# Two layers of attention and mixture-of-experts: the last two phases made one, h kept turned, semaphores cleared a phase later

## The edit

It has five parts.

1. `end_phase` only keeps the list of the phase's semaphores. The second barrier goes; POOL clears them early in the next phase: behind its counters (`route_counters`) in the two routing phases, behind its first gathers in `experts` of layer 0, behind its memsets in `attention1`. At the very end of the program the clear and the barrier stay.
2. In `attention1`, `layer_norm` writes h into a ring of three tiles `hrow`, and `h_out` writes the turned h into `Hn[:, b]`, where the rows of h stood. `layer_norm(b)` waits, from b = 3, until tile b-3 has been turned and its store to `token_rows` has landed.
3. So `turn_shared` with DVE's copy goes, and in the shared expert all 15 `turn`s with ACT's 15 copies: `up` reads the turned h straight from `Hn`.
4. `shared_expert` becomes a class whose parts are called inside the block of `experts` of layer 1, ahead of the slots. PE's turn(0) and turn(1) of the slots stand before down(14) of the shared expert; DVE's first weight copies and row copies stand before its last add of the shared expert. The expert's weight pieces, turned rows and result tiles lie in `Hn`, in tiles that the shared expert has finished with.
5. In both layers DVE's start of `experts` is reordered: weight copies first, row copies behind them.

```diff
         def end_phase():
-            nc.clear_and_free_semaphores(phase_sems)
+            c["retired"] = list(phase_sems)
             phase_sems.clear()
-            nc.all_engine_barrier()
...
-        shared_expert(nc, sem, alloc, c, moe1, routing, weights, shared, out)
-        end_phase()
-        experts(nc, sem, alloc, c, moe1, routing, weights, out)
-        end_phase()
+        experts(nc, sem, alloc, c, moe1, routing, weights, out, shared=shared)
+        nc.clear_and_free_semaphores(phase_sems)
+        nc.all_engine_barrier()
...
-                pool.tensor_scalar(c["Hn"][:, b], c["X"][:, b], rs[:], nm[:], ALU.mult, ALU.add).then_inc(h_ready, 1)
+                if b >= 3:
+                    pool.wait_ge(hT_done, b - 2)
+                    pool.wait_ge(c["hn_stored"][1][b % 3], 16 * (b // 3))
+                pool.tensor_scalar(hrow[b % 3][:], c["X"][:, b], rs[:], nm[:], ALU.mult, ALU.add).then_inc(h_ready, 1)
...
                 act.wait_ge(hT_done, b + 1)
-                if b >= 1:
-                    act.wait_ge(lg_done, b)
-                act.activation(hT[:].rearrange("p c t -> p (c t)"), IN[:, 0:D], ACT.Copy).then_inc(hT_ready, 1)
+                act.activation(c["Hn"][:, b], IN[:, 0:D], ACT.Copy).then_inc(hT_ready, 1)
...
-                    last = pe.matmul(HB[f % 4][:, 0:P], w1[:, i, f * P:(f + 1) * P], xT[n % 2][:, i],
+                    last = pe.matmul(HB[f % 4][:, 0:P], w1[:, i, f * P:(f + 1) * P], c["Hn"][:, S0 + n, i * P:(i + 1) * P],
...
-                if n + 2 < N:
-                    turn(n + 2)
+                if n == N - 1:
+                    ahead_of_last()
                 down(n)
...
+            def turn_first():
+                if first:
+                    pe.wait_ge(first.share_ready, 1)
+                turn(0, 0, 0)
+                turn(1, 1, 0)
+            if first:
+                first.tensor(pe, turn_first)
+            else:
+                turn_first()
             pe.wait_ge(weights["loaded"], 32 * E)
             up(0, 0, 0)
+            if first:
+                pe.wait_ge(first.y_added, first.N)
             paired(pe, n_slots, slot)
...
+            def bring_first():
+                if first:
+                    dve.wait_ge(first.hid_done, FC * (first.N - 1))
+                dve.wait_ge(weights["loaded"], 32 * E)
+                dve.wait_ge(weights["b2_loaded"], 16)
+                bring_w1(0, 0)
+                if NP == 1:
+                    bring_w1(1, 1)
+                if first:
+                    dve.wait_ge(first.hid_done, FC * first.N)
+                in_out(0, 0)
+                in_out(1, 1)
+            if first:
+                first.vector(dve, bring_first)
+            else:
+                bring_first()
+            if NP == 2:
+                bring_w1(1, 1)
             paired(dve, n_slots, slot)
```

More of the change, by code:

```diff
@@ L99, in build @@
         c["late_loaded"] = nc.alloc_semaphore("late_loaded")
-        c["hn_stored"] = [nc.alloc_semaphore(f"hn_stored{layer}") for layer in range(2)]
+        c["hn_stored"] = [[nc.alloc_semaphore(f"hn_stored{layer}_{i}") for i in range(n)] for layer, n in ((0, 1), (1, 3))]
         moe0 = Moe(0, 14, 512, a["L0_ffn_w1"], a["L0_ffn_w2"], a["L0_ffn_b2"], ACT.Gelu)
@@ L1154, in turn_h @@
                 for i in range(DC):
-                    last = pe.transpose(IN[:, i * P:(i + 1) * P], c["Hn"][:, b, i * P:(i + 1) * P], c["ident"][:])
+                    last = pe.transpose(IN[:, i * P:(i + 1) * P], hrow[b % 3][:, i * P:(i + 1) * P], c["ident"][:])
                 last.then_inc(hT_done, 1)
[L1158 to L1162, removed]
             def up_shared(first, end):
                 if first == 0:
-                    pe.wait_ge(hx_ready, 1)
+                    pe.wait_ge(hT_ready, 1)
                     pe.wait_ge(shared["loaded"], 16 * 3)
@@ L1193, in logits @@
                 for i in range(DC):
-                    last = pe.matmul(Y[:, 0:E], hT[:, i], wr[:, i], start=(i == 0), stop=(i == DC - 1))
+                    last = pe.matmul(Y[:, 0:E], c["Hn"][:, b, i * P:(i + 1) * P], wr[:, i], start=(i == 0), stop=(i == DC - 1))
                 last.then_inc(lg_done, 1)
@@ L1743, in gather_first @@
     pool.wait_ge(made, 4)
-    pool.wait_ge(c["hn_stored"][moe.layer], 16 * B)
+    stored = c["hn_stored"][moe.layer]
+    for i, sem in enumerate(stored):
+        pool.wait_ge(sem, 16 * ((B + len(stored) - 1 - i) // len(stored)))
     for n in range(2):
@@ L1859, in _, with __init__ @@
             slot_rows(dve, routing, r, T, inverted, made)
-def shared_expert(nc, sem, alloc, c, moe, routing, weights, shared, out):
-    FC, N, S, S0 = moe.FC, B - SHARED_EARLY, moe.slots, SHARED_EARLY
-    w1, w2 = shared["w1"], shared["w2"]
-    with ExitStack() as stack:
-        sb = alloc(stack)
-        two = range(2)
-        xT = [sb(f"xT{i}", [P, DC, P]) for i in two]
-        hid = [sb(f"hid{i}", [P, FC, P]) for i in two]
+class SharedExpert:
+    def __init__(self, nc, sem, sb, c, moe, routing, weights, shared, out, bank, hid):
+        FC, N, S, S0 = moe.FC, B - SHARED_EARLY, moe.slots, SHARED_EARLY
+        w1, w2 = shared["w1"], shared["w2"]
         warm = sb("warm", [P, 1])
@@ L1909, in _, with tensor @@
             gather_first(pool, c, routing, moe, weights, made)
-        @block.tensor
-        def _(pe):
-            def turn(n):
-                if n >= 1:
-                    pe.wait_ge(xT_ready, n)
-                for i in range(DC):
-                    last = pe.transpose(T[:, i * P:(i + 1) * P], c["Hn"][:, S0 + n, i * P:(i + 1) * P], c["ident"][:])
-                last.then_inc(xT_done, 1)
+        def tensor(pe, ahead_of_last):
             def up(n):
-                pe.wait_ge(xT_ready, n + 1)
                 for f in range(FC):
@@ L1936, in down @@
                 last.then_inc(y_done, 1)
-            turn(0)
-            turn(1)
             pe.wait_ge(shared["loaded"], 16 * 3)
@@ L2035, in experts @@
             sums_got, biased = [sem(f"sums_got{i}") for i in two], sem("biased")
+        first = shared and SharedExpert(nc, sem, sb, c, moe, routing, weights, shared, out, bank, hid)
         block = stack.enter_context(nc.Block(no_gpsimd_drain=True))
@@ L2039, in _ @@
         def _(sp):
+            if first:
+                first.sync(sp)
             if late is not None:
@@ L2067, in get_sums @@
                     ).then_inc(sums_got[n % 2], 16)
+            if first:
+                first.gpsimd(pool)
             for n in range(2, AHEAD):
                 gather(n)
+            if not first:
+                nc.clear_and_free_semaphores(c["retired"])
             if out is not None:
```

101 lines of the change are left out of this document (43 added, 58 removed).

## What the kernel has to compute

```python
x = x + attention(layernorm(x), ctx, bias0, mask0)    # 16 heads, layer 0
x = x + moe0(layernorm(x))      # moe0 adds its own input too: clip(h + two of 14 experts, hidden 512)
x = x + attention(layernorm(x), ctx, mask1)           # layer 1
h = layernorm(x)
shared = gelu(h @ Wfc_s + bfc_s) @ Wproj_s + bproj_s  # hidden 1024, every row
probs, chosen = top_k(softmax(h @ Wr), 2)             # 2 of 8 experts, hidden 1024
routed = sum(gate[:, e] * (gelu(h @ Wfc[e] + bfc[e]) @ Wproj[e] + bproj[e]) for e in chosen)
x = x + shared + routed
```

## Where the time went without the edit

| | |
|---|---|
| median of 3 runs | 975.86 us (975.44 to 976.85) |
| profiled execution | 974.42 us, span 972.5 us |
| mean granted clock of PE | 0.982 |
| PE busy | 922.1 us, 95% of the span |
| DVE, ACT, POOL busy | 511.5, 501.7, 436.8 us |

### Its profile

How to read it: one execution, slowest core, us unless ns; L and a number is a source line. 1 busy time by engine, 2 the same in 40 slices (tenths; PEclk the granted TensorE clock), 3 DMA queues, 4 the chain that set the end, 5 groups by cost and what they waited for, 6 DMA issues and landing times. The chain is left out here.

```text
span 972.5 us, 25476 instructions
## 1 busy us (share of the span) xinstructions
PE 922.1 (95%) x7420; PEld 830.1 (85%) x7421; DVE 511.5 (53%) x2152; ACT 501.7 (52%) x1425; POOL 436.8 (45%) x570
## 2 busy tenths in 40 slices
PE   5999999798999999789999899998999999999996
PEld 4788888697999999668878799997999999999996
DVE  3988988563444344279999553321333333333331
ACT  3877778233434343289999553332434334334332
POOL 5778885103555554535664420001244434434433
PEclk9999999899999999889999999999999999999999
DMA  8776674742222222353321299001111111111110
GB/s 263 236 229 202 185 240 149 286 137 93 70 70 70 71 69 65 127 168 88 91 62 44 69 376 341 18 28 33 34 59 53 51 56 46 47 53 54 50 33 1
DMA packets 98569, 107.36 MB, mean 110 GB/s; under 512 B 9858, under 2 KB 83992, under 8 KB 98234
## 3 DMA queue, kind: packets, MB, share of 16 engines
q1 hardware_dynamic: 88160, 80.76, 25.7%
q0 software_dynamic: 9936, 25.32, 8.7%
q10 hardware_dynamic: 394, 0.31, 0.1%
HBM read 86.68 MB, written 21.50 MB: 111 GB/s over the span
## 5 line engine op out<-in xcount | busy, mean ns | idle before, releaser
L2104 PEld LDWEIGHTS experts_bank<-xT,wp 128*128 128x128 f32 x1968 | 235.6, 194 | 8.4 <-issue 4.3
L2104 PE MATMUL experts_bank<-xT,wp 128*128 128x128 f32 x1968 | 236.3, 277 | 3.8 <-issue 2.0
L2146 ACT ACTIVATE Hn<-experts_bank,vecT 128x128 f32<-128x128 f32 x312 | 114.5, 367 | 167.5 <-PE experts_bank L2104 146.3
L1737 POOL DMA_INDIRECT rows<-token_rows,src x84 | 82.6, 984 | 179.9 <-DVE dst L1732 108.1
L2114 PE MATMUL experts_bank<-w,Hn 128*128 x624 | 142.6, 382 | 0.0
L2163 DVE COPY wp<-w 128x1024 f32 x123 | 90.4, 735 | 96.4 <-PE experts_bank L2104 95.5
L2114 PEld LDWEIGHTS experts_bank<-w,Hn 128*128 128x128 f32 x624 | 115.5, 190 | 15.8
L2146 ACT ACTIVATE hid<-experts_bank,vecT 128x128 f32<-128x128 f32 x180 | 66.0, 367 | 101.5 <-PE experts_bank L2104 92.0
L2114 PE MATMUL experts_bank<-w,hid 128*128 x360 | 85.0, 379 | 0.0
L2057 POOL DMA_INDIRECT out_dram<-yb,dst x39 | 41.2, 1056 | 90.2 <-DVE yb L2186 90.2
L1286 ACT ACTIVATE E<-U,mn 128x128 f32<-128x128 f32 x256 | 79.6, 392 | 2.2 <-DVE mn L1368 2.2
(11 more groups left out here) (286 smaller groups left out, 1569.6 us busy)
## 6 DMA issues: line engine op xcount, KB each, us to landing
w<-in_fside_Bx16xSxS_dram SPq DMA_DIRECT2D x32, 512.0 KB, 4.9
w<-in_L_ffn_w_dram SPq DMA_DIRECT2D x28, 512.0 KB, 6.4
w<-in_L_ffn_Wfc_dram SPq DMA_DIRECT2D x8, 1024.0 KB, 13.8
w<-in_L_ffn_Wproj_dram SPq DMA_DIRECT2D x8, 1024.0 KB, 12.7
token_rows<-Hn SPq DMA_DIRECT2D x32, 128.0 KB, 4.6
y<-token_outputs SPq DMA_DIRECT2D x16, 256.0 KB, 3.2
ctx<-in_ctx_dram SPq DMA_DIRECT2D x26, 128.0 KB, 4.5
keys_values<-WT SPq DMA_DIRECT2D x12, 256.0 KB, 2.0
```

What stands on the lines that cost most here:

```text
L1737: pool.indirect_dma_start(out=weights["rows"][:, n % 2], out_offset=None, in_=c["hn"], in_offset=bass.IndirectOffsetOnAxis(ap=routing["src ...
L2104: last = pe.matmul(HB[f % 4][:, 0:P], piece[:, i, (f % CF) * P:(f % CF + 1) * P], xT[par][:, i], start=(i == 0), stop=(i == DC - 1))
L2146: act.activation(hid[par][:, f], HB[f % 4][:, 0:P], moe.act, bias=bias).then_inc(hid_ready, 1)
```

## On the chip

| | before | after |
|---|---|---|
| median | 976.36 us (975.44 to 976.91, 4 runs) | 962.88 us (961.55 to 965.25, 4 runs) |
| profiled execution, span | 974.42, 972.5 us | 961.55, 959.6 us |
| mean granted clock of PE | 0.982 | 0.988 |
| PE busy | 922.1 us | 914.1 us |

The granted clock is TensorE's clock as a share of full speed: 1.00 is 2.4 GHz, 0.50 is 1.2 GHz.

A forecast was written before the change was run, and what follows sets the result against it. PE's own work and its rests were taken as the bound. 5.69 + 2.86 + 2.7 - 0.1 - 0.1 + 0.2 - 1.7 = 9.55 us gained, so a median of 966.4 us, range 963.5 to 969.6.

The forecast's parts named there:

- The seam of shared expert and slots: Between shared expert and layer 1's slots: turns moved ahead, up(0) and up(1) follow directly, 13.27 to 7.58, gain 5.69 us.
- cover: At up(0) of layer 1's slots: DVE's preparation takes 2.5 to 3.2 us, hidden under PE's 4.0, 0.8 or more spare.
- The turns: In the shared expert's dense stretch: 13 turns of 0.22 us each go from PE's path, gain 2.86 us.
- The four barriers: Second barrier at four seams, priced at its own length: 1.0 + 0.4 + 0.5 + 0.8, gain 2.7 us.
- The clock at the shared expert's start: After a 4.0 us rest there PE likely resumes at 1.2 GHz: loss of 0 to 3.4 us, 1.7 taken.
- `layer_norm`'s wait: In `attention1`, the new wait for a tile's turn and store costs nothing, with 9.0 us to spare.
- the rivals: Shared-start clock kept 0.20, low twice as long 0.12, turns hidden 0.06, seam held up 0.05, last two together 0.03, h-ring 0.02.
- what the barriers hide: At four seams: all engines and the next phase's DMA issues stand in the barrier, so whole phases start earlier; 2.7 us.
- the term "0 to 0.6 lost" at the end: At the program's end: the kept barrier has two phases' semaphores to clear, 0 to 0.6 us lost, 0.1 taken.
- the order at layer 0's start: Start of layer 0's slots, weight copies first: from 0.3 us gained to 0.4 lost, 0.1 lost taken.
- the seam to `attention1`: Between layer 0's slots and `attention1`: the second barrier goes, gain 0.5 us.
- the end of `attention1`: Without the second transpose and its copy, `up_shared` needn't wait 0.43 us for DVE: gain 0 to 0.43, 0.2 taken.

The follow-up runs named there:

- barriers only: Kernel before with all clears deferred, no second barrier at the seams, and its two last phases left apart: 968.93 us, ratio to before 0.9936.
- turns back: Changed kernel with two idle transposes put back between up and down of 13 shared expert tiles: 964.09 us, ratio to before 0.9879.
- preparation behind: Changed kernel with the slots' first turns and copies moved behind down(14) and the last add: 970.29 us, ratio to before 0.9928.
- shared start filled: Changed kernel with 32 identity transposes in PE's rest at the shared expert's start: 960.72 us, ratio to before 0.9824.
- old order: Changed kernel with row copies ahead of weight copies again at the start of layer 0's slots: 961.57 us, ratio to before 0.9849.

## Review

### Why the prediction was wrong, and what of it held

*What held.* The seam of shared expert and slots gave 6.26 - 0.44 = 5.8 (5.69 forecast), with cover and clock as said. The turns gave 2.80 by the run that put them back (2.86). The four barriers gave 1.02, 0.53, 0.82 and 0.70, 3.1 together (2.7). The clock at the shared expert's start cost 1.47 (1.7 taken, of 0 to 3.4); the rest of 3.96 and the half-clock stretch behind it came as described, the length of the rest by some luck, since both its terms were 0.2 short (the four chunks 2.02 against 1.8, gelu 5.58 behind PE's start against 5.38). `layer_norm`'s wait cost nothing. None of the rivals came true.

*The step that failed* is the one on what the barriers hide: "All engines stand in it, the DMA issues of the next phase also, so whole phases start earlier." The sum priced each barrier at its own length and every phase between them as unchanged. The rows to doubt that were at hand: in the first 6.80 us of `attention1` the clock was 0.50, and the length of that stage is not fixed. The opening gained 1.58 in the profiles, and both kernels are equal there at an equal clock. Over runs it is not one number: in six executions without barriers up to that point (the changed kernel and the experiments barriers only, turns back, preparation behind, shared start filled, old order) the opening took 34.8 to 37.2, 35.5 on average; in five of before, with and without POOL's memsets, 36.0 to 36.9, 36.6 on average. So on average 1.1 of the 1.58 is the change, and the rest is what this execution happened to get. The two ends of the six, turns back and shared start filled:

```profile
396.55:431.38 34.83, 28.78 (x255) 23.55 (x256) 20.44 (x116) 23.37 (x67) 16.16 (x35) 0.90 0.54 173
397.76:434.97 37.21, 31.62 (x255) 25.54 (x256) 20.52 (x116) 23.36 (x67) 16.25 (x35) 0.82 0.51 158
```

The low stretches of the five are 6.8 and 6.8 us, once 6.8 and 3.4. Of the six, two have 3.4 and 3.4, three have 6.8 and 3.4 with 1.4 to 1.5 of the 6.8 ahead of PE's first matmul, and the slowest has 6.8 and 6.8, as before the change.

By the mean clocks the changed kernel spends 36.9 - 28.4 = 8.5 us less at half clock, and 3.4 of it was forecast at the slots' start. The other 5.1 are worth at most half, 2.6 us; and where PE has no work left they are worth nothing: behind the last matmul the clock is 0.75 over 7.71 us before and 0.87 over 6.63 after, which is 3.9 and 1.7 us low. Less these 2.1 it is some 1.5 us, by estimate. With the 1.2 at the end (next) and the 0.6 between profile and median that is most of the missing 4; the low end of the range, 963.5, allowed for none of them.

That the barriers have a part in this is shown by the run with barriers only, which defers the clears with them: 29.4 low us over ten runs, 36.9 before. That the link is PE's shorter rest is argued and not shown: the rest ahead of the opening is 3.7 us in all six executions, and their low stretches differ.

*The second miss* is the term "0 to 0.6 lost" at the end. The clear of two phases' semaphores did cost about 0.3 (6.63 against 6.32 in the kernel with only its clears deferred), but the end got 1.08 shorter, since POOL's one pause of 1.4 us left the last gather. The row for it stood in the trace of before (2.80 of idle behind which "issue" stands, where the gather ahead of it has 1.39), but the prediction reads no row of the end of the program. It stands one slot earlier in the changed kernel and all eight built on it, and at the last gather in the kernel before and the five built on it with its barriers; in the kernel before with only its clears deferred it is at neither. So it is no chance of one run. What places it stays open: not three, five or eight more POOL instructions, nor the count of POOL's DMAs (207 before and after). Other traffic doesn't explain it either: from 960 to 968 us before and from 943 to 949 in the changed kernel the DMA rows show no queue, not one of instructions either, but that of POOL's own gathers and scatters.

*Mis-sized terms:* the order at layer 0's start cost 0.45 (0.1 taken, bound 0.4), the seam to `attention1` gave 0.82 (0.5), and the end of `attention1` at most 0.59 (0.2), of which the kernel before with only its clears deferred has 0.32 without that edit, so 0.27. These nearly cancel.

*Still open:* which of the barriers lengthens the low clock of `attention1`'s opening, and how. All four put back bring low us to 34.8, the one next to it to 29.8, and with four runs each these two aren't far apart.

### What to carry to other kernels

Price a stage that the trace shows at half clock as a range and not as a constant: here a change that left the stage's work alone shortened it by 1.1 us on average and by 1.58 in one pair of profiles. Filling PE's rest ahead of it with transposes that nobody reads shows how much of it was clock (here 1.5 us each at two places). Put what a new phase needs first in front of the last dense work of the old one; that was worth 4.5 us here: 2.2 of rest, 1.7 of clock, and the turns. And read the last microseconds behind the last matmul instruction by instruction, since here a pause there was paid in full and the same pause one slot earlier was free.

### What the runs showed of the hardware that was not expected

- The same code at the same place runs with different low-clock stretches from one execution to the next: the opening of `attention1` took 34.83 us in one kernel and 37.21 in another whose instructions are the same up to there, and the four runs of the changed kernel have mean clocks of 0.983, 0.983, 0.987 and 0.988.
- In all profiles but one POOL pauses once, for 1.44 to 1.47 us more than usual, at one of the last two gathers of the launch: the last in the kernel before and what was built on it with its barriers, the one ahead of it in the changed kernel and all that was built on that, its version with the barriers put back included. In the kernel before with only its clears deferred every gather starts 0.26 us behind the landing.
